# Four layers of attention and MLP on one core: MLP inputs turned early, values one bank a slot, rope three slots ahead, another tail, and cosines multiplied from PSUM

### Which function is being tuned?

```
h = layernorm(x) * gain(cond) + shift(cond)
x = x + softmax(q k^T * head_dim**-0.5) v @ Wo + bo      # self, then cross
x = x + gelu(h @ W1 + b1) @ W2 + b2                      # layer 2: (a + b) * gelu(gate + b)
```

### Which lines change?

MLP items whose input falls into a narrow slot turn it (and modulate it on ScalarE) before the heads' product rather than after. Rope's q and k are projected three slots ahead of their scores instead of two. Values come one bank a slot over four slots, ordered by half of the heads, and the heads' product waits only for its half. The last three MLP items have slots of their own for norm, up projection, gelu and down projection (the last attention slot is 127). The cosine product reads q and k from the PSUM bank, which is free only when VectorE has multiplied it; ScalarE's copy stays for the sine. GpSimd normalizes as x * rstd + offset, with two small operations more, instead of (x - mean) * rstd. One of the two buffers of masked keys moves from `unrotated` to half of `oT`.

```diff
-    return 2
+    return 3 if is_rope(i) else 2
...
-TAIL_UP = {ITEMS - 3: SLOTS, ITEMS - 2: SLOTS + 4, ITEMS - 1: SLOTS + 5}
-TAIL_DOWN = {ITEMS - 3: SLOTS + 3, ITEMS - 2: SLOTS + 6, ITEMS - 1: SLOTS + 6}
+TAIL_NORM = {ITEMS - 3: SLOTS + 1, ITEMS - 2: SLOTS + 2, ITEMS - 1: SLOTS + 5}
+TAIL_UP = {ITEMS - 3: SLOTS + 3, ITEMS - 2: SLOTS + 4, ITEMS - 1: SLOTS + 5}
+TAIL_GELU = {ITEMS - 3: SLOTS + 3, ITEMS - 2: SLOTS + 5, ITEMS - 1: SLOTS + 5}
+TAIL_DOWN = {ITEMS - 3: SLOTS + 5, ITEMS - 2: SLOTS + 6, ITEMS - 1: SLOTS + 6}
...
 def norm_slot(i):
-    return up_slot(i) if is_mlp(i) else FIRST[i] - lead(i) - 1
+    return TAIL_NORM.get(i, up_slot(i)) if is_mlp(i) else FIRST[i] - lead(i) - 1
...
+def early_norms_at(n):
+
+    return [i for i in range(ITEMS) if norm_slot(i) == n and n in NARROW_NO and is_mlp(i)]
+
+
 def norms_at(n):
-    return [i for i in range(ITEMS) if norm_slot(i) == n]
+    return [i for i in range(ITEMS) if norm_slot(i) == n and i not in early_norms_at(n)]
 
 
 def wide_qk_at(n):
-    return [m for m in (n + 1, n + 2) if m in WIDE_NO and m - lead(QUAD[m][0]) == n]
+    return [m for m in (n + 2, n + 3) if m in WIDE_NO and m - lead(QUAD[m][0]) == n]
...
 def wide_v_at(n):
-    return [(i, part) for i in WIDE_ITEMS for part in range(4) if FIRST[i] + part // 2 == n]
+    return [(i, part) for i in WIDE_ITEMS for part in range(4) if FIRST[i] + part == n]
...
+def gelus_at(n):
+    return [i for i in MLP_ITEMS if TAIL_GELU.get(i, up_slot(i)) == n]
...
+        for i in early_norms_at(n):
+            place(("norm", i))
         if pair_end(n - 2):
             pe = max(pe, probs[n - 2])
             place(("heads8", n - 2))
...
             if m in ROPE_NO:
-                dve += 1.4
+                dve = max(dve, act) + 1.4
+                for j in range(2):
+                    free[places["qk", m, j][0][0]] = dve - 0.7 * (1 - j)
...
-        k_masked = [u[:].rearrange("p i c -> p (i c)").rearrange("p (v c) -> p v c", v=QUADS) for u in unrotated]
...
+        k_masked = [unrotated[0][:].rearrange("p i c -> p (i c)").rearrange("p (v c) -> p v c", v=QUADS), oT[1][:, QUADS:2 * QUADS, :]]
...
                 if i in ROPE_NO:
-                    return unrotated_ready, 2 * ROPE_NO[i] + key[2] + 1
+                    return by_cos_ready, 2 * ROPE_NO[i] + key[2] + 1
...
+                nc.gpsimd.tensor_tensor(minus_rstd[p][:], rstd[p][:], minus_one[:], ALU.mult).then_inc(minus_ready, 1)
+                pool.wait_ge(minus_ready, k + 1)
+                nc.gpsimd.tensor_tensor(offset[p][:], mean_var[p][:, :, 0], minus_rstd[p][:],
+                                        ALU.mult).then_inc(offset_ready, 1)
+                pool.wait_ge(offset_ready, k + 1)
...
                 for b in range(NB):
-                    last = nc.gpsimd.tensor_scalar(normed[p][:, b, :], xs[p][:, b, :], mean_var[p][:, b, 0:1],
-                                                   rstd[p][:, b:b + 1], ALU.subtract, ALU.mult)
+                    last = nc.gpsimd.tensor_scalar(normed[p][:, b, :], xs[p][:, b, :], rstd[p][:, b:b + 1],
+                                                   offset[p][:, b:b + 1], ALU.mult, ALU.add)
...
+                wide = [x for x in WIDE_ITEMS if x < i and ATT_ITEM[x] % 2 == 1]
+                if e % 2 == 1 and wide and NARROW_ITEMS[e - 2] < wide[-1]:
+
+                    pool.wait_ge(out_projected, OUT_NO[wide[-1]] + 1)
...
             def take_v(i, part):
-                e, (b, half) = WIDE_ITEM[i], divmod(part, 2)
+                e, (half, b) = WIDE_ITEM[i], divmod(part, 2)
...
                     take_back(n - 2)
+                for i in early_norms_at(n):
+                    modulate(i)
                 if pair_end(n - 2) and n - 2 != LAST:
                     copy_heads8(n - 2)
...
-                for i in ups_at(n):
+                for i in gelus_at(n):
                     gelu(i)
...
                     nc.vector.tensor_tensor(by_cos[k % 2][:, j, :].rearrange("p (j n) -> p j n", n=P),
-                                            unrotated[k % 2][:, j, :].rearrange("p (j n) -> p j n", n=P), cos,
+                                            ring(("qk", m, j)).rearrange("p (j n) -> p j n", n=P), cos,
                                             ALU.mult).then_inc(by_cos_ready, 1)
...
-                pe.wait_ge(v64_ready, 4 * e + 4)
+
+                pe.wait_ge(v64_ready, 4 * e + 2 * (q // 2) + 2)
...
             def project_v(i, part):
-                s, (b, half) = sub(i), divmod(part, 2)
+                s, (half, b) = sub(i), divmod(part, 2)
...
                     turn_back(n - 2)
+                for i in early_norms_at(n):
+                    turn_norm(i)
                 if pair_end(n - 2):
                     apply_probs8(n - 2)
```

More of the change, by code:

```diff
@@ L197 @@
     j for j in outs_at(n) + downs_at(n) if stats_slot(j) == n] if i + PAIRS < ITEMS])
-NORMT_NO = numbered(i for n in range(START, END) for i in norms_at(n))
+NORMT_NO = numbered(i for n in range(START, END) for i in early_norms_at(n) + norms_at(n))
 CTX_TURN_AT = {4 + p: p for p in range(PAIRS)}
@@ L384, in build @@
         minus_half = sb("minus_half", [P, NB])
+        minus_one = sb("minus_one", [P, NB])
         zero = sb("zero", [P, 1])
@@ L392, in build @@
         rstd = several("rstd", PAIRS, [P, NB])
+        minus_rstd = several("minus_rstd", PAIRS, [P, NB])
+        offset = several("offset", PAIRS, [P, NB])
         normed = several("normed", PAIRS, [P, NB, P])
@@ L399, in build @@
         ctx_rstd = several("ctx_rstd", PAIRS, [P, NB])
+        ctx_minus_rstd = several("ctx_minus_rstd", PAIRS, [P, NB])
+        ctx_offset = several("ctx_offset", PAIRS, [P, NB])
         ctxT = several("ctxT", PAIRS, [CD, W])
@@ L459, in build @@
         rstd_ready = sem("rstd_ready")
+        minus_ready = sem("minus_ready")
+        offset_ready = sem("offset_ready")
         normed_ready = sem("normed_ready")
@@ L466, in build @@
         ctx_rstd_ready = sem("ctx_rstd_ready")
+        ctx_minus_ready = sem("ctx_minus_ready")
+        ctx_offset_ready = sem("ctx_offset_ready")
         ctx_normed_ready = sem("ctx_normed_ready")
@@ L599, in _ @@
             nc.gpsimd.memset(minus_half[:], -0.5).then_inc(consts_ready, 1)
+            nc.gpsimd.memset(minus_one[:], -1.0).then_inc(consts_ready, 1)
             nc.gpsimd.memset(zero[:], 0.0).then_inc(consts_ready, 1)
@@ L607, in _ @@
                 nc.gpsimd.memset(v64[c][:, :, :, HALF:HALF + 1], 1.0).then_inc(consts_ready, 1)
-            pool.wait_ge(consts_ready, 12)
+            pool.wait_ge(consts_ready, 13)
             def normalize(i):
@@ L642, in normalize_ctx @@
                 pool.wait_ge(ctx_rstd_ready, p + 1)
+                nc.gpsimd.tensor_tensor(ctx_minus_rstd[p][:], ctx_rstd[p][:], minus_one[:],
+                                        ALU.mult).then_inc(ctx_minus_ready, 1)
+                pool.wait_ge(ctx_minus_ready, p + 1)
+                nc.gpsimd.tensor_tensor(ctx_offset[p][:], ctx_mean_var[p][:, :, 0], ctx_minus_rstd[p][:],
+                                        ALU.mult).then_inc(ctx_offset_ready, 1)
+                pool.wait_ge(ctx_offset_ready, p + 1)
                 pool.wait_ge(ctx_turned, p + 1)
                 for b in range(NB):
-                    last = nc.gpsimd.tensor_scalar(ctx_in[p][:, b, :], ctx_in[p][:, b, :], ctx_mean_var[p][:, b, 0:1],
-                                                   ctx_rstd[p][:, b:b + 1], ALU.subtract, ALU.mult)
+                    last = nc.gpsimd.tensor_scalar(ctx_in[p][:, b, :], ctx_in[p][:, b, :], ctx_rstd[p][:, b:b + 1],
+                                                   ctx_offset[p][:, b:b + 1], ALU.mult, ALU.add)
                 last.then_inc(ctx_normed_ready, 1)
@@ L1032, in _ @@
                     make_mods(0)
-            dve.wait_ge(consts_ready, 12)
+            dve.wait_ge(consts_ready, 13)
             for n in range(START, END):
@@ L1326, in _ @@
             project_mods(0)
-            pe.wait_ge(consts_ready, 12)
+            pe.wait_ge(consts_ready, 13)
             for n in range(START, END):
```

### What does the profiler show before the change?

The page is one execution under the profiler, slowest core; times in us unless marked ns, Lnnn a source line. Parts: engine busy times, 40 slices in busy tenths (PEclk is TensorE's granted clock), DMA queues, the critical chain, the costliest instruction groups (busy, mean ns, idle before and its releaser), DMA issues.

```text
span 773.3 us, 24085 instructions
## 1 busy us (share of the span) xinstructions
PE 709.7 (92%) x10088; PEld 586.2 (76%) x10088; DVE 516.0 (67%) x822; ACT 438.1 (57%) x942; POOL 385.6 (50%) x464
## 2 busy tenths in 40 slices
PE   5988978899999999999999999999999988888776
PEld 3766656677877887888888888887888876667655
DVE  4688866778789879768645446555545646898561
ACT  3566866466455345546466454556456446767662
POOL 5255535999999989989611301110111403535231
PEclk9999999999999999999999999999999999999999
DMA  8430000000000020000003000000000000000000
GB/s 322 164 111 3 3 2 1 2 2 3 3 1 3 2 103 10 2 2 2 2 2 111 2 2 2 2 2 3 2 1 3 2 1 2 3 2 3 8 2 21
DMA packets 5674, 17.72 MB, mean 23 GB/s; under 512 B 1472, under 2 KB 3776, under 8 KB 4800
## 3 DMA queue, kind: packets, MB, share of 16 engines
q1 hardware_dynamic: 5568, 16.18, 5.7%
HBM read 15.65 MB, written 0.52 MB: 21 GB/s over the span
## 4 chain that ended last, share of the span: by engine, by line
PE 76%; DVE 13%; ACT 4%; issue 3%; POOL 3%; DMA 0%; POOLq 0%; ACTq 0%; DVEq 0%
PE ps L1136 9%; PE ps L1320 9%; PE ps L1252 8%; PE ps L1296 7%; PE ps L1253 7%; DVE top L933 7%; PE ps L1165 6%; PE ps L1103 5%; PE ps L1188 5%; PE ps L1112 5%; PE ps L1122 5%; DVE shifted L946 4%; PE ps L1201 4%; PE ps L1277 2%; PE ps L1151 2%
## 5 line engine op out<-in xcount | busy, mean ns | idle before, releaser
L734 ACT ACTIVATE probsT<-ps 128x512 f32<-128x512 f32 x216 | 121.8, 597 | 243.9 <-PE ps L1165 237.1
L933 DVE TENSOR_REDUCE top<-ps 128x8 f32<-128x1024 f32 x128 | 156.3, 1221 | 48.3 <-PE ps L1103 36.4
L614 POOL TENSOR_TENSOR var_eps<-mean_var,epsilon 128x2 f32<-128x2 f32 x48 | 9.9, 206 | 301.9 <-DVE mean_var L889 301.9
L946 DVE TENSOR_TENSOR shifted<-ps,top 128x1024 f32<-128x1024 f32 (+1 forms) x128 | 141.0, 1102 | 4.4
L661 POOL TENSOR_TENSOR qk<-unrotated,small_sb 128x512 f32<-128x512 f32 x64 | 103.5, 1638 | 15.9 <-ACT unrotated L813 15.7
L1025 DVE TENSOR_TENSOR xs<-ps,xs 128x256 f32<-128x256 f32 x48 | 20.3, 423 | 110.0 <-PE ps L1320 80.3
L1165 PE MATMUL ps<-small_sb,shifted 64*128 64x64 f32 x2048 | 90.5, 229 | 1.0 <-issue 0.9
L1165 PEld LDWEIGHTS ps<-small_sb,shifted 64*128 64x128 f32 x2048 | 76.4, 140 | 13.2 <-issue 2.6
L997 DVE TENSOR_TENSOR by_cos<-unrotated,small_sb 128x512 f32<-128x512 f32 x64 | 78.9, 1257 | 10.6 <-ACT unrotated L813 9.5
L1136 PEld LDWEIGHTS ps<-v,probsT 128*64 128x64 f32 x2048 | 65.2, 137 | 22.4 <-issue 14.5
L667 POOL TENSOR_TENSOR qk<-by_cos,qk 128x512 f32<-128x512 f32 x64 | 81.8, 1299 | 0.0
(11 more groups left out here) (112 smaller groups left out, 1265.4 us busy)
## 6 DMA issues: line engine op xcount, KB each, us to landing
wide_w<-weights_dram SPq DMA_DIRECT2D x4, 2048.0 KB, 8.7
w_sb<-weights_dram SPq DMA_DIRECT2D x3, 512.0 KB, 12.0
wide_w<-mod_w_dram SPq DMA_DIRECT2D x1, 1408.0 KB, 9.9
small_sb<-small_dram SPq DMA_DIRECT2D x1, 1233.5 KB, 6.9
w_sb<-weights_dram SPq DMA_DIRECT2D x4, 256.0 KB, 11.6
w_sb<-weights_dram SPq DMA_DIRECT2D x1, 768.0 KB, 14.3
xs<-x_dram SPq DMA_DIRECT2D x4, 128.0 KB, 3.2
out_dram<-xs SPq DMA_DIRECT2D x4, 128.0 KB, 1.9
```

The costliest lines, as they stand in the source:

```text
L734: nc.scalar.activation(probsT[PROBS_AT[n]][:, :, HALF * half:HALF * half + HALF], ring(("turned", n, half)).rearrange("p (j n) -> p j n", ...
L933: nc.vector.tensor_reduce(top[k % 2][:].rearrange("p (h b) -> p h b", h=banks), score_blocks(n), AX.X, ALU.max, negate=True).then_inc(top_ ...
L946: nc.vector.tensor_tensor(shifted[k % 2][:, 0:some * each, :].rearrange("p (h b) m -> p h b m", b=each), score_blocks(n)[:, 0:some], top[k ...
```

### What were the times without the change?

| what | before |
|---|---|
| time, median of three runs | 775.23 us |
| profiled execution, time / span | 775.4 us / 773.3 us |
| granted TensorE clock, mean | 0.987 |
| busy share of the span: PE / DVE / ACT / POOL | 92% / 67% / 57% / 50% |
| chain that ended last, share by engine | PE 76%, DVE 13%, ACT 4%, issue 3%, POOL 3% |

### Faster or slower?

The edit cost 1.0% of the run time.

The changed kernel takes 780.28 us (median of 13 runs, 778.91 to 785.22) against 773.63 us of the kernel before in the same runs: a ratio of 1.010, 95% interval 1.0085 to 1.0115. It is slower by 1.0%, where 763 us had been forecast. The profiled execution has a span of 779.7 us (before 773.3), a mean granted clock of 0.996 (before 0.987), and every engine is busy for less: VectorE 481.6 us (before 516.0), GpSimd 342.2 us (385.6), TensorE 707.2 us (709.7). Less work and a better clock took longer, so the time lies in new waits.

The account below looks back on a forecast made before the run. The prediction took TensorE to bound the kernel's middle, with time to be had only where TensorE waits. Its terms, 9 + 2 + 4 - 3 = 12 us, took 775.2 to 763 us, range 754 to 771 us.

Parts of the forecast that it names:

- the middle is bound by TensorE: Between 200 and 620 us TensorE's matmuls are busy 416.1 of 420 us, so lighter VectorE and GpSimd gain next to nothing.
- Turning MLP inputs earlier and projecting rope's q and k a slot earlier: Where TensorE waits for modulated MLP inputs (6.2 us) and at rope's start (2.7 us): both hidden, 9 us gained.
- matmuls that run slowly after a wait: Matmuls behind the waits for MLP inputs and rope's q and k: some 2 us gained.
- The new order of the tail: At the kernel's end, waits of 2.7 and 2.2 us behind up projections go; counted as 4 us gained.
- The new waits: In rope, banks come free later but spread values lighten the ring: 0.1 us in each of 32 slots, 3 us lost.
- The price of the held banks: Rope's q and k banks come free only after VectorE's product, at 231.6 instead of 230.75; part of the 3 us lost.
- The strongest way to the other side: TensorE waits the whole 0.8 us in all 32 rope slots, ends gain half: 793 us; slower had chance 0.08.

### Why was the prediction wrong?

The main cause of the slower time is that two parts of the change make TensorE wait at the heads' product in the wide layers, where it was the limit and had no slack. From the first heads' product of the wide layers to the last, the kernel before took 462.1 us, the changed one 482.7 us, and the changed one with those two parts undone 461.7 us. The larger part is the values spread over four slots: put into the kernel before alone they made it 1.5% slower (786.8 us), 13.3 us of it in these layers. The smaller is the cosine product from PSUM: in the changed kernel with only the values put back to two banks a slot, rope still took 252.3 us, and with the cosine from SBUF as well 244.1 us. Over the whole kernel the changed one took 780.3 us, with the values put back 767.6 us, with only the cosine from SBUF 776.3 us, and with both undone 764.0 us.

That the middle is bound by TensorE was right. VectorE's work fell by 34.4 us and GpSimd's by 43.3 us, and no stretch of the wide layers became shorter by that. The same reading says that every wait put before TensorE there counts in full, which the forecast then did not apply to its own terms.

Turning MLP inputs earlier and projecting rope's q and k a slot earlier was forecast at 9 us, and at 2 us more for matmuls that run slowly after a wait. These waits did shrink: that for the modulated input fell from 7.7 to 2.9 us, that for the rotated q and k from 2.7 us to none. A wait for GpSimd's normed input, which had no term in the sum, rose from 1.5 to 3.7 us. The first heads' product of the wide layers came 7.0 us earlier, and the part after the last one is 7.2 us shorter, the tail among it: 14.3 us, where these terms and the tail were forecast at 15. That the size fits so well is in part luck. The cosine from PSUM, which the forecast counted only as a loss, has a share in it: with the values two banks a slot the beginning took 155.5 us with it and 158.3 us with the cosine from SBUF. With both costly parts undone, the rest of the change made the kernel 1.1% faster (764.0 against 774.8 us), 9 to 11 us. The parts were not run one by one, so the split among them is read from the traces and not shown by a run.

The new order of the tail, forecast at 4 us: right by the traces. From the end of the last exponentials to the end of the span it is 19.4 us, before 23.7 us, and both of the waits that the forecast named shrank to 0.14 us, from 2.7 and 2.2 us.

The new waits, forecast at 3 us: this step failed. The words were that spreading the values over four slots lightens the ring of PSUM banks, so 0.1 us of new waits in each of 32 rope slots; the measured loss was 20.7 us, 12.7 in rope and 8.0 in layer 2, which had no term at all in the sum. The spread was read as relief because it asks for fewer banks in a slot. It was not asked where in TensorE's order the bank is projected and who reads it next. In the kernel before all four banks were projected in the item's first two slots, and the third heads' product found them copied long ago. In the changed one the fourth bank is the last work of the item's fourth slot and the third heads' product the next work of TensorE, with ScalarE's copy of 0.58 us and its hand-overs between them: 0.88 us of idling, in seven of eight items of layer 2 and, at 0.88 to 0.97 us, in four of eight in rope. The relaxed wait (each product asks only for its half of the values) cannot help there, since that half is the fresh one. Projecting only the fourth bank a slot earlier gave layer 2 back 5.7 of its 8.0 us.

The price of the held banks was closer and still too low. The forecast had the banks of q and k, from which the cosine product now reads, free 0.8 us later and counted 0.1 us of it. With the values back at two a slot it cost rope 252.3 - 244.1 = 8.2 us, 0.26 us in each of 32 slots. The heads' product waited for VectorE only once, 0.56 us. In five slots the ring put it on the bank of the turned heads instead, whose copy ScalarE makes last (0.72 to 0.77 us each), and in three on a bank of an up projection (1.02 to 1.27 us); in the slot looked at, the banks of q and k were free later still. In this ring of four, holding a bank longer moved the wait to other banks. Over the whole kernel the cost is smaller, some 4 us, as the beginning gains.

The strongest way to the other side, in which TensorE waits the whole 0.8 us in every rope slot and the ends gain only half (26 us of waits, 793 us in all), had one right place, rope's banks, and the wrong size: 8.2 us. More than half of the loss came from a part of the change that it did not mention.

The Trainium skill, Perfetto Trace Analysis, section Matmuls, asks for independent matmul groups to rotate through different PSUM banks, so that emptying one overlaps the next group. This case agrees for the held banks, which cost rope 8.2 us. The wait for the values is of another kind: in the changed kernel with the cosine from SBUF the third product of four rope items stood on the banks of q and k and still waited 0.88 to 0.97 us for the copy of the values.

### What carries over to other kernels?

Before work of the limiting engine is moved, look at what stands right behind it in that engine's program: if the next instruction reads the result through a copy by another engine, the whole hand-over becomes idle time, and spreading the work evenly can create that where lumping it did not. Where PSUM banks are handed out by a model, a longer hold on one bank has to be followed to the bank that the next user gets in its place. And when an engine that is not the limit gets lighter, price only what the change makes the limiting engine wait for.

### What did the runs show of the hardware?

VectorE's cosine product of 128x512 took 679 to 1835 ns with both inputs in SBUF (mean 1257) and 678 to 693 ns with one of them in PSUM (mean 686). GpSimd's sine product, which ran beside it, fell with it from 1638 to 1276 ns. Both came back (1199 and 1618 ns) in the run in which the cosine read SBUF again and the values were put back. The Trainium skill, SBUF — State Buffer, section Who interferes with whom, says that a VectorE instruction with two SBUF inputs contends with a GpSimd instruction that reads SBUF, and one with at most one SBUF input does not, outside the two-port modes, which a product of two tensors does not have; the rows agree.

GpSimd's normalization of 128x128 took 815 ns as (x - mean) * rstd and 448 ns as x * rstd + offset, with both scalars read per partition in both forms. The two small operations that make the offset took 195 ns each. Per item of two sequences that is 2 x 815 = 1630 against 2 x 448 + 2 x 195 = 1286 ns, without the hand-overs.

In the kernel before, TensorE ran at half of its clock (1.2 instead of 2.4 GHz) from 152.4 us on, where it had just idled 2.74 us for the rotated q and k; rope's scores took 1.89 us there and 1.17 us at full clock. The first fence is the stretch, the second the timeline:

```profile
152.40:155.80 3.40, 3.40 (x64) 3.01 (x64) 1.68 (x2) 0.00 (x0) 3.21 (x5) 0.50 0.00 0
```

```profile
152.15 1.89 PE L1112 MATMUL ps<-qk 32*128 32x128 f32 x32 [2.74 <-POOL qk L667]
```

In the changed kernel with the cosine from SBUF the same followed a wait of 2.10 us for GpSimd: from 153.1 to 157.0 us the granted clock was 0.50. The changed kernel does not have the wait for the rotated q and k, and its clock is 1.00 in the stretch from 130 to 160 us, before 0.94. That suggests that a wait taken away at rope's entry was worth more than its own length; no run took it away alone.
